# Dense rows of a two-layer graph network: fp32 products replaced by exact bf16 parts, panel as weights

## What was changed

Every fp32 number of X is split into three bf16 parts: the upper and lower 16 bits of its word hold the top and low parts (the low part is written over the lower bits), and a middle part goes to the second half of Y. PE makes the remainders by products with an identity and a negative identity, ACT rounds them: 25 cuts a layer of up to two tiles, ten ahead of step 0 and four in each of the next steps. The panels become fp16 and are now PE's weights; X's words stream past them as 512 bf16 columns, and the middle parts as 256 more. The group's product then has nodes' features in its columns, so ACT copies it and PE turns it (four fp32 matmuls) before DVE adds it. X is loaded again at the end of each layer; the accumulator is cleared by ACT and no longer by POOL.

```diff
-    assert ST * GROUP + TD == ET and WINDOW * (ND + 1) < ST and NT <= ST and ST % 2 == 0
+    assert ST * GROUP + TD == ET and WINDOW * (ND + 2) + LEAD <= ST and NT <= ST and ST % 2 == 0
     QROW0 = TD // QUAD
     CODES = SPAN * NT
     HALVES = ((0, SPLIT), (SPLIT, NT))
     BY_DVE = 4
-    SLICES = DC * NT
+    cut = [(i, 2) for i in range(NT - 2, 0, -2)] + [(0, 1)]
+    EARLY, PER_STEP = 10, 4
+    assert len(cut) <= EARLY + PER_STEP * (WINDOW + LEAD)
+    cut_of = {j: k for k, (i, n) in enumerate(cut) for j in range(i, i + n)}
+    turned_whole = [cut_of[i] >= EARLY + PER_STEP * i + PER_STEP // 2 for i in range(NT)]
...
-        panel = yflat.rearrange("p (b h n) -> p b h n", b=2, h=NT)
+        panel = yflat[:, 0:NT * P].bitcast(F16).rearrange("p (b h n) -> p b h n", b=2, h=NT)
+        x_mid = yflat[:, NT * P:2 * NT * P].bitcast(BF16).rearrange("p (t d) -> p t d", t=NT)
+        x_halves = X[:, :, :].rearrange("p t d -> p (t d)").bitcast(BF16).rearrange("p (t d k) -> p t d k", t=NT, k=2)
+        x_low, x_top = x_halves[:, :, :, 0], x_halves[:, :, :, 1]
+        x_parts = (x_top, x_mid, x_low)
+        x_ends = x_halves.rearrange("p t d k -> p t (d k)")
+        prods = [yflat[:, NT * P // 2 * b:NT * P // 2 * b + 2 * D] for b in range(2)]
+        last_step = {WINDOW * (w + 2) + LEAD - 1: w for w in range(ND)}
...
+                    if L == 1:
+                        sp.dma_start(X[:, SEVEN * k:SEVEN * (k + 1), :], tile_rows(h_d, P * SEVEN * k, SEVEN, P)
+                                     ).then_inc(x_again, 16)
+                    elif k < SEVEN - 1:
+                        sp.dma_start(X[:, SEVEN * k:SEVEN * (k + 1), :], tile_rows(x, P * SEVEN * k, SEVEN, P)
+                                     ).then_inc(x_again, 16)
+                    else:
+                        sp.dma_start(X[:, SEVEN * k:NT - 1, :], tile_rows(x, P * SEVEN * k, SEVEN - 1, P)
+                                     ).then_inc(x_again, 16)
+                        sp.dma_start(X[0:LAST, NT - 1, :], x[P * (NT - 1):N, :]).then_inc(x_again, 16)
...
-                    if L == 0 and t == 2 * GROUP:
-                        pool.memset(acc[:, :, :], 0.0).then_inc(acc_step, 1)
...
+            pool.wait_ge(x_again, 16 * (SEVEN + 1))
             in_pairs(pool, NT, stage)
-            for b in range(2):
-                pool.wait_ge(sums_staged[b], (NT + 1 - b) // 2)
-            pool.memset(acc[:, :, :], 0.0).then_inc(acc_step, 1)
...
+            def keep_product(L, st):
+                if st in last_step:
+                    w = last_step[st]
+                    act.wait_ge(prod_made, ND * L + w + 1)
+                    act.activation(prods[w % 2], DB[w % 2][:, 0:2 * D], ACT.Copy).then_inc(prod_kept, 1)
+            def keep_mids(L, first):
+                for k in range(first, min(first + 2, len(cut))):
+                    i, n = cut[k]
+                    act.wait_ge(rest_made, len(cut) * L + k + 1)
+                    act.activation(x_mid[:, i:i + n, :].rearrange("p t d -> p (t d)"), DB[k % 2][:, 0:n * D], ACT.Copy
+                                   ).then_inc(mid_made, 1)
+            def keep_lows(L, first):
+                for k in range(first, min(first + 2, len(cut))):
+                    i, n = cut[k]
+                    act.wait_ge(low_left, len(cut) * L + k + 1)
+                    act.activation(x_low[:, i:i + n, :].rearrange("p t d -> p (t d)"), DB[k % 2][:, 0:n * D], ACT.Copy
+                                   ).then_inc(low_made, 1)
...
+            def clear_sums(cols):
+                n = cols.stop - cols.start if isinstance(cols, slice) else 2 * P
+                return act.activation(acc[:, :, cols], small[:, 12:13].unsqueeze(2).to_broadcast([P, DC, n]), ACT.Copy)
             act.wait_ge(fill_set, 2)
+            clear_sums(slice(0, ACCW)).then_inc(acc_step, 1)
+            for k in range(0, EARLY, 2):
+                keep_mids(0, k)
+                keep_lows(0, k)
...
+            keep_mids(1, 0)
+            for k in range(4):
+                act.wait_ge(h_stored[k], 16 * (NG7 if k < 3 else 1))
+            keep_lows(1, 0)
+            for k in range(2, EARLY, 2):
+                keep_mids(1, k)
+                keep_lows(1, k)
...
+            def rests(L, first):
+                for k in range(first, min(first + 2, len(cut))):
+                    i, n = cut[k]
+                    q = len(cut) * L + k
+                    if L == 0:
+                        for g in sorted({i // SEVEN, (i + n - 1) // SEVEN} - groups_in):
+                            pe.wait_ge(x_in[g], 32 if g == SEVEN - 1 else 16)
+                            groups_in.add(g)
+                    if k > 1:
+                        pe.wait_ge(low_made, q - 1)
+                    o = DB[k % 2][:, 0:n * D]
+                    pe.matmul(o, ident[:, :], X[:, i:i + n, :].rearrange("p t d -> p (t d)"), start=True, stop=False)
+                    pe.matmul(o, minus_i[:, :], x_top[:, i:i + n, :].rearrange("p t d -> p (t d)"),
+                              start=False, stop=True).then_inc(rest_made, 1)
+            def lows(L, first):
+                for k in range(first, min(first + 2, len(cut))):
+                    i, n = cut[k]
+                    pe.wait_ge(mid_made, len(cut) * L + k + 1)
+                    pe.matmul(DB[k % 2][:, 0:n * D], minus_i[:, :], x_mid[:, i:i + n, :].rearrange("p t d -> p (t d)"),
+                              start=False, stop=True, skip_group_check=True).then_inc(low_left, 1)
+            for k in range(0, min(EARLY, 8), 2):
+                rests(0, k)
+                lows(0, k)
             pe.wait_ge(win_set, 1)
...
-                for j in range(max(a, lo), min(b, hi)):
-                    c, h = j // NT, j % NT
-                    if j == 0:
+                for h in range(max(a, lo), min(b, hi)):
+                    if h == 0:
                         pe.wait_ge(evac_done, 2 * (NPAN * L + panels_by[w]))
                         if w > 1:
                             pe.wait_ge(acc_step, acc_dense[L][w - 2])
-                        if L == 0 and w == 0:
-                            for k in range(SEVEN):
-                                pe.wait_ge(x_in[k], 16 if k < SEVEN - 1 else 32)
-                    last = pe.matmul(DB[w % 2][:, c * P:(c + 1) * P], X[:, h, c * P:(c + 1) * P], panel[:, w % 2, h, :],
-                                     start=(h == 0), stop=(h == NT - 1))
-                    if j == SLICES - 1:
-                        last.then_inc(dense_done, 1)
+                        if w == 0:
+                            pe.wait_ge(low_made, len(cut) * (L + 1))
+                    pe.matmul(DB[w % 2][:, 0:2 * D], panel[:, w % 2, h, :], x_ends[:, h, :], start=(h == 0), stop=(h == NT - 1),
+                              skip_group_check=True)
+                    last = pe.matmul(DB[w % 2][:, 0:2 * D].rearrange("p (d k) -> p d k", k=2)[:, :, 1], panel[:, w % 2, h, :],
+                                     x_mid[:, h, :], start=False, stop=(h == NT - 1), skip_group_check=True)
+                    if h == NT - 1:
+                        last.then_inc(prod_made, 1)
+            def turn_product(L, w):
+                pe.wait_ge(prod_kept, ND * L + w + 1)
+                ends = prods[w % 2].rearrange("p (d k) -> p d k", k=2)
+                for c in range(DC):
+                    for k in range(2):
+                        last = pe.matmul(DB[w % 2][:, c * P:(c + 1) * P], ends[:, c * P:(c + 1) * P, k], ident[:, :],
+                                         start=(k == 0), stop=(k == 1))
+                last.then_inc(dense_done, 1)
...
+                if not turned_whole[i]:
+                    pe.wait_ge(low_made, len(cut) * L + cut_of[i] + 1)
                 for c in range(DC):
-                    last = pe.transpose(TB[:, c * P:(c + 1) * P], X[:, i, c * P:(c + 1) * P], ident[:, :])
+                    if turned_whole[i]:
+                        last = pe.transpose(TB[:, c * P:(c + 1) * P], X[:, i, c * P:(c + 1) * P], ident[:, :])
+                        continue
+                    for k, part in enumerate(x_parts):
+                        last = pe.matmul(TB[:, c * P:(c + 1) * P], part[:, i, c * P:(c + 1) * P], minus_i[:, :],
+                                         start=(k == 0), stop=(k == len(x_parts) - 1))
...
+                first_cut = EARLY + PER_STEP * st
+                rests(L, first_cut)
                 dense(L, st, lo, lo + (hi - lo) // chunks)
                 if st > 0:
                     shift(L, st - 1)
+                lows(L, first_cut)
                 for _, _, unit_parts in units_at[st]:
                     pe.wait_ge(hist_ready, e + 1)
                     for part in unit_parts:
...
                     e += 1
                 if st < NT:
                     turn_x(L, st)
+                rests(L, first_cut + 2)
                 if L == 0:
                     pe.wait_ge(hist_ready, e + 1)
                     degrees(e)
```

(88 more changed lines are left out.)

## The program it belongs to

```python
edge_index = jnp.stack([src, dst])
x = _layernorm(x + L0(x, edge_index, weight, bias))
#   L0: summed = segment_sum(x[src], dst); agg = summed / max(deg, 1)
#       out = concat([x, agg]) @ weight; out / norm(out) + bias
x = _layernorm(x + L1(x, ..., src, dst))
#   L1: h = x * rsqrt(deg_out); m = segment_sum(h[src], dst) * rsqrt(deg_in)
#       x1 = m @ W_gc + b_gc + x @ W_res + b_res
#       y = x1 + top2_of_64_experts(x1); normalized over the nodes, * gamma + beta
```

## Baseline

| what | us |
|---|---|
| median of the timed runs | 2239.59 |
| profiled execution, its own time | 2236.61 |
| its span in the profile | 2234.7 |
| PE busy (85% of the span) | 1891.5 |
| POOL busy (62%) | 1385.6 |
| DVE busy (58%) | 1287.2 |
| ACT busy (27%) | 605.8 |
| layer 0 gathers, first and last start | 20.6 and 741.0 |
| layer 1 gathers, first and last start | 855.8 and 1476.9 |

### Its profile

One profiled execution on the slowest core, in us unless ns is written; L12 is line 12 of the kernel. 1 busy time (PEld: TensorE's weight loads), 2 busy tenths in 40 slices (PEclk: granted clock), 3 DMA queues, 4 the chain that ended last, 5 costly groups with the idle time before them and its releaser, 6 DMA issues.

```text
span 2234.7 us, 49652 instructions
## 1 busy us (share of the span) xinstructions
PE 1891.5 (85%) x15088; PEld 1547.8 (69%) x15088; DVE 1287.2 (58%) x3827; ACT 605.8 (27%) x1544; POOL 1385.6 (62%) x1353
## 2 busy tenths in 40 slices
PE   1799999999997746999999999877628999989757
PEld 0588888888885432788888888646517778778635
DVE  6988888888875494455555455226713333333295
ACT  0222222222220333222222222024332222222227
POOL 5577777777777665777777777735744444444300
PEclk9999999999998787999999999979859999999959
DMA  5344444344436105334443433532128765476763
GB/s 182 91 123 129 124 128 126 118 125 131 127 105 204 45 12 186 113 112 115 116 114 113 116 114 112 185 109 53 45 62 266 248 216 179 128 232 188 232 209 115
DMA packets 217122, 304.32 MB, mean 136 GB/s; under 512 B 46418, under 2 KB 164233, under 8 KB 216956
## 3 DMA queue, kind: packets, MB, share of 16 engines
q0 software_dynamic: 58576, 146.85, 22.8%
q1 hardware_dynamic: 103388, 101.82, 14.2%
q10 hardware_dynamic: 54992, 53.49, 7.7%
HBM read 289.58 MB, written 57.83 MB: 155 GB/s over the span
## 4 chain that ended last, share of the span: by engine, by line
PE 58%; DVE 11%; POOL 10%; DMA 9%; issue 8%; SPq 1%; DVEq 1%; ACT 1%; POOLq 0%; ACTq 0%
PE bank L1095 20%; POOL gath L707 9%; DMA acc<-x_scratch,acc 5%; PE bank L1303 5%; PE bank L1294 5%; PE bank L1051 4%; PE bank L1131 4%; PE bank L1113 4%; PE bank L1066 4%; PE bank L1117 4%; PE bank L1192 2%; DVE Y L1898 1%; DVE oh_lo L1481 1%; PE bank L1077 1%; DMA gath<-h_scratch,idx_t 1%
## 5 line engine op out<-in xcount | busy, mean ns | idle before, releaser
L707 POOL DMA_INDIRECT gath<-in_x_dram,idx_t x480 | 543.7, 1133 | 183.1 <-issue 139.6
L1095 PE MATMUL bank<-Y,X 128*128 128x128 f32 x5096 | 627.5, 277 | 0.0
L1095 PEld LDWEIGHTS bank<-Y,X 128*128 128x128 f32 x5096 | 610.9, 193 | 19.7 <-issue 2.5
L707 POOL DMA_INDIRECT gath<-h_scratch,idx_t x480 | 476.1, 992 | 172.5 <-issue 136.5
L837 ACT ACTIVATE Y<-bank 128x400 f32<-128x400 f32 (+1 forms) x416 | 184.2, 494 | 638.4 <-PE bank L1117 638.4
L1481 DVE TENSOR_TENSOR oh_lo<-iota_lo,lohi_t 128x512 bf16<-128x512 bf16 x392 | 268.1, 684 | 0.4 <-DVE flag_s L1455 0.2
L1515 DVE TENSOR_TENSOR acc<-acc,bank 128x256 f32 x240 | 101.1, 421 | 236.7 <-issue 219.9
L802 POOL DMA_INDIRECT y_scratch<-acc x96 | 97.6, 1017 | 215.3 <-DVE acc L1875 210.2
L1503 DVE TENSOR_SCALAR codes<-iota_code,code_t 128x784 bf16<-128x784 f16 x456 | 173.8, 433 | 62.1 <-PE bank L1117 61.7
L1051 PE MATMUL bank<-gath,sums_work 128*32 128x256 f32 x1920 | 175.4, 396 | 37.6 <-DMA gath<-h_scratch,idx_t 28.8
L1294 PE MATMUL bank<-acc 128*128 128x128 f32 x1552 | 203.9, 286 | 0.3 <-ACT acc L955 0.3
(11 more groups left out here) (244 smaller groups left out, 2456.1 us busy)
## 6 DMA issues: line engine op xcount, KB each, us to landing
acc<-in_L_gnn_w_dram SPq DMA_DIRECT2D x101, 512.0 KB
acc<-in_L_gnn_w_dram ACTq DMA_DIRECT2D x96, 512.0 KB
y_scratch<-bias_s ACTq DMA_DIRECT2D x49, 256.0 KB
y_scratch<-bias_s SPq DMA_DIRECT2D x98, 128.0 KB
Y<-y_scratch SPq DMA_DIRECT2D x14, 896.0 KB
acc<-in_L_gnn_b_dram ACTq DMA_DIRECT2D x96, 128.0 KB
gath<-in_x_dram,idx_t POOLq DMA_INDIRECT x480
gath<-h_scratch,idx_t POOLq DMA_INDIRECT x480
```

The lines of the kernel that those rows point to most:

```text
L707: pool.indirect_dma_start(out=gath[:, half, k, :], out_offset=None, in_=table, in_offset=bass.IndirectOffsetOnAxis(ap=idx_t[:, TD + t:TD + ...
L1095: last = pe.matmul(DB[w % 2][:, c * P:(c + 1) * P], X[:, h, c * P:(c + 1) * P], panel[:, w % 2, h, :], start=(h == 0), stop=(h == NT - 1))
```

## Forecast, written ahead of the run

The prediction took POOL's gathers to bound both gather layers. From 2239.6 us it subtracted 15 (POOL's waits on PE) and 3 (memset), added 8 (layer 1's late cuts) and 6 (reloads): 2236 us, range 2208 to 2264.

## Measured

The edit cost 2.2% of the run time.

The kernel after takes 2290.2 us (median of 9 runs, 2284.11 to 2302.69) against 2239.59 before: a ratio of 1.0219 with a 95% interval of 1.0196 to 1.0242, so it is 2.2% slower. The ratio is to the kernel before measured again beside it (ten executions, median 2240.53 us; one of 3244.15 us is left out of the ratio). The time went to the gather layers, and there to their first steps.

What follows compares the result with a forecast made beforehand.

Steps and rivals of the forecast that it cites:

- The cost of the cuts at the layers' heads: Layer heads: ten cuts ahead of step 0 leave 3 us of the start-up gain; layer 1's first cuts cost 8 us.
- the slow side: Early steps' cuts stretch four steps per layer by 4 us each, reloads fully exposed: 2268 us; slower by over 0.5% 0.29.
- The dense tile: Gather layers' dense product: 492 ns a node tile before, 0.38 us after, freeing 140 us over 1274 tiles.
- The turns of the products: In the gather layers, turning 26 products on PE takes back 26 us.
- POOL sets the pace, so that at most 15 us can come back: Gather layers: POOL, not the dense product, sets the pace; gain at most POOL's waits on PE, about 15 us.
- the 620 us that the forecast had worked out: Layer 1: 480 gathers at 1.29 us each, issue included, take POOL 620 us.
- The memset: Start-up chain: the accumulator's memset leaves POOL, where it stretched a DVE cast to 11.5 us; 3 us of gain counted.
- The reloads: X's 6.4 MB reload behind Y's adds 16 us of transfer per layer, of which 3 us each is expected exposed.

## Afterwards

### Why the prediction was wrong

The forecast was 2236 us, within a range of 2208 to 2264; the kernel took 2290.2.

The main cause: X has to be split into its three parts before the first dense product of each layer. These cuts run two at a time, and the first pairs stand at the head of the layer, in front of the first sums that free the gather buffers. They are a chain of PE products with ACT's roundings between them, in which PE itself works for 3.04 of each pair's 3.75 us. With the splitting left out the kernel took 2244.68 us instead of 2290.2, 45.5 of the 50.6 us lost.

**The cost of the cuts at the layers' heads: mis-sized, the largest miss.** The forecast let the ten cuts ahead of layer 0 hide almost wholly behind its start (a net gain of 3 us with the memset gone), counted 8 us for layer 1, and nothing on the path for the fifteen cuts in the first four steps, except in its account of the slow side. Leaving the splitting out gave back 20.3 us at the start of layer 0, 8.7 in its next four steps, 16.8 at the start of layer 1 and 0.7 in its next four: 46.5 us by the profiles. In layer 1 one pair ran ahead of the first gather and four behind it, in 17.2 us, so the 20 us of the forecast for five pairs were about right. What it left out came behind them: a sixth pair (3.4 us), the panel products (2.7 us), which before the change had run ahead of the first gather, and the remainders of a seventh pair (2.3 us). So the first sums started 26 us after the first gather, where the forecast compared with the 10 us of the first eight gathers.

**The slow side did not add up.** The forecast gave it 2268 us. Its two conditions were 4 us more in each of four steps per layer (32 us) and reloads fully exposed (2 times 16 us where 6 were counted, 26 us more), and with 2236 us these make 2294. The measured time lies near that by luck: the four steps behind the first shift came out 10.7 and 2.4 us longer, not 16 each, the reloads cost about 3 us a layer, and the largest parts were the two heads.

**The dense tile: a wrong count on both sides.** The forecast took 492 ns a tile before, from busy time divided by products, and 0.38 us after. Starts in the timeline show 0.445 us before: a busy time counts the tail of the last matmul of every run, a pitch does not. After, the pitch was 0.43 us, because the middle parts' product goes to every second fp32 column of PSUM and holds PE for 0.17 us where adjacent columns need 0.11. Written to adjacent columns the tile took 0.325 us and the kernel 2257.08 us. So PE was freed of 19 us of dense work instead of 140. The turns of the products took 27 us, as forecast (26), and six matmuls in place of two for a turned tile of X another 15, which the forecast had left out. PE's busy time rose by 73 us where a fall by 35 was forecast; 62 us of it were gone with the splitting left out.

**POOL sets the pace, so that at most 15 us can come back: half wrong.** The forecast read POOL's small waits on PE, 8.4 us between 200 and 680 us (layer 0), as POOL being the limit. In that same stretch PE waited 0.3 us for gathers; in layer 1, between 1000 and 1400 us, POOL waited 4.6 us for PE and PE not at all for gathers. The one that waits least sets the pace, and that was PE. Layer 1's windows followed PE's work, 43.2 us after against 42.5 before. But POOL was close behind. With PE made faster (no splitting, adjacent columns) layer 1 needed 618.7 us against 621.1 before, with PE now waiting for gathers, at the 620 us that the forecast had worked out. In layer 0 that floor was not firm. With adjacent columns alone four steps there fell to about 44 us, where 32 gathers at the forecast's 1.43 us, issue included, are 46; the mean gather fell too, from 1133 to 1083 ns, and no run shows why.

**The memset: the mechanism borne out by the rows, the net wrong.** With the memset gone from POOL the DVE cast took 0.71 us instead of 11.50, and the first shift of layer 0 came 11.6 us earlier without the cuts; with them it came 8.7 us later. No run put the memset back alone. The second memset, between the layers, had hidden in a wait: without it POOL's wait for the stored rows grew from 26.6 to 38.6 us, about the 10.7 us that the memset had taken, and with neither splitting nor reload the gap between the layers was 114.8 us, as before. The Trainium skill, "SBUF — State Buffer", section "Who interferes with whom", says that VectorE in a two-port mode contends with GpSimd for a port pair, and that whoever issues first has it for the whole instruction while the other is fully blocked. The trace agrees on the blocking, in that the cast ended 0.43 us after the memset. It does not settle the order, as the cast's row starts 0.31 us before the memset's, while a gather on POOL ran until then.

**The reloads: right in the trace, smaller in the whole.** The forecast took 3 us a layer. With the second reading of X in place the last sums of a layer start about 7 us after the last gather, at the end of layer 0 (7.27) and of layer 1 (7.04); without it 4.14 and 4.12 us, as before the change. That is 3 us a layer, by gathers that land later beside X's transfers. Leaving the reload out gave the kernel 3.1 us. What remains between the run with neither splitting nor reload, 2241.62 us, and the kernel before is within their interval.

What stays open. The splitting (45.5 us) was taken out alone, and the reload (about 3) beside it. How much of the splitting's cost its place in the order makes, and how much its length, no run tells: none moved it. The slower dense steps of layer 1 (5.9 us) were put down to the turns of products and of X by starts in the trace only. The work behind the last gather took 757.8 us in the profile before and 761.4 to 769.1 in the five others. About 3 us of that are the reload, where it is there; the rest is not explained, and single profiles don't tell whether it is the change or the spread between executions.

### What to carry to other kernels

Preparation that a new operand format needs stands at the head of the stage; count it as a serial chain, with the work that it pushes behind itself, and ask what the engine that feeds the stage does meanwhile. Take the cost of a matmul from the distance between starts, not from its span or from a busy time, and check the output's address pattern as well as the number of columns. Of two engines that hardly wait for each other, the one that waits less sets the pace, and the other's margin is all that a faster first one can gain.

### What the runs showed of the hardware

A bf16 matmul of 256 columns that writes every second fp32 of a PSUM bank held TensorE for 0.17 us, and the 512-column one behind it for 0.26; with adjacent addresses they took 0.11 and 0.22 us, together 0.325 against 0.43 us. At the granted clock of 1.00 (2.4 GHz) 768 columns, one a cycle, are 0.32 us, so loading the weights ahead of each of the two cost nothing that shows. A moving operand that repeats every element (the same top part twice, step 0) streamed as fast as the plain words: 0.43 us a tile with either. The memset of 12768 fp32 a partition on GpSimd and a VectorE cast of 784 elements beside it ended 0.43 us apart, the cast after 11.50 us; with the memset gone the cast took 0.71 us. Where transfers of 896 KB were issued until less than 2 us before a layer's last gather, or beyond it, its sums started 6.95 to 7.79 us behind it; where the last transfer had gone out 18 us or more before, 4.12 to 4.17 us.
